# Who computes the low halves of the feed-forward operands: a VectorE subtraction, or a TensorE addition of minus the high half followed by a ScalarE eviction

### What does this kernel compute?

```python
h = _layernorm(x) * (1 + ca) + sa
x = x + ga * mamba(h)          # conv, silu, delta/B/C projections, scan over 2048 steps, out projection
h = _layernorm(x) * (1 + cb) + sb
shared = silu(h @ shared_gate_w) * (h @ shared_up_w) @ shared_down_w      # 256 -> 512 -> 256
x = x + gb * (shared + routed(h))                                         # top 1 of 8 experts
```

### What does the change do?

In the scan's slots, TensorE multiplies the bfloat16 high part by minus the identity and adds the product to the bank that holds the transposed operand; ScalarE then evicts what is left in the bank as the low part. The two VectorE subtractions are gone there. The transposes are written as one accumulation group that stays open. The low x high passes move one slot later: those of the gate stand at the head of the up slot, and those of the down product in the slot after it, before the next tile's transposes. The sum into the residual (RES) moves from slot 8 to slot 9. The steps behind the scan keep their VectorE subtractions.

```diff
-IN_T, IN_HI, IN_LO, GATE, UP, TANH, HID, HID_T, HID_HI, HID_LO, DOWN, RES = 0, 1, 2, 2, 3, 3, 4, 5, 6, 7, 7, 8
+IN_T, IN_HI, IN_LO, GATE, UP, TANH, HID, HID_T, HID_HI, HID_LO, DOWN, RES = 0, 1, 2, 2, 3, 3, 4, 5, 6, 7, 7, 9
...
 # ScalarE, ffn_slot
+                if (u := tile_at(f, j, HID_LO)) is not None:
+                    act.wait_ge(S["ats"], q + u + 1)
+                    nc.scalar.activation(flat(aT[:, u % 2, 1, :, :]), PS[:, 6, :], ACT.Copy).then_inc(S["atl"], 1)
+                if (u := tile_at(f, j, IN_LO)) is not None:
+                    act.wait_ge(S["hts"], q + u + 1)
+                    nc.scalar.activation(flat(hT[:, u % 2, 1, :, :]), PS[:, 2, 0:D], ACT.Copy).then_inc(S["htl"], 1)
...
 # VectorE
+            V.tensor_scalar(nid[:, :], ident, -1.0, None, ALU.mult).then_inc(S["nid"], 1)
...
-            def low_parts(f, j):
-                q = f * U
-                if (u := tile_at(f, j, HID_LO)) is not None:
-                    v.wait_ge(S["atv"], q + u + 1)
-                    V.tensor_tensor(flat(aT[:, u % 2, 1, :, :]), PS[:, 6, :], flat(aT[:, u % 2, 0, :, :]),
-                                    ALU.subtract).then_inc(S["atl"], 1)
-                if (u := tile_at(f, j, IN_LO)) is not None:
-                    v.wait_ge(S["htv"], q + u + 1)
-                    V.tensor_tensor(flat(hT[:, u % 2, 1, :, :]), PS[:, 2, 0:D], flat(hT[:, u % 2, 0, :, :]),
-                                    ALU.subtract).then_inc(S["htl"], 1)
...
                 if s == 0:
                     y_out(f, 1)
+                    last_sum(NC - 2, 0)
...
 # TensorE
+            def turned(bank, n, src, sname):
+                for k in range(n):
+                    last = T.matmul(PS[:, bank, k * P:(k + 1) * P], src[:, k * P:(k + 1) * P], ident, start=(k == 0), stop=False,
+                                    is_transpose=True, skip_group_check=True)
+                last.then_inc(S[sname], 1)
...
+            def take_high_off(bank, high, sname):
+                T.matmul(PS[:, bank, 0:high.shape[1]], nid[:, :], high, start=False, stop=True, skip_group_check=True).then_inc(S[sname], 1)
+
+            def gate_low(f, u):
+                q = f * U
+                pe.wait_ge(S["htl"], q + u + 1)
+                low_passes(PS[:, 4, :], KD, hT[:, u % 2], lambda k: wgu(WSh, k, 0)).then_inc(S["gg"], 1)
...
                 if (u := tile_at(f, j, UP)) is not None:
+                    gate_low(f, u)
...
                 if (u := tile_at(f, j, GATE)) is not None:
                     pe.wait_ge(S["htv"], q + u + 1)
+                    take_high_off(2, flat(hT[:, u % 2, 0, :, :]), "hts")
                     if there(f, u - 1):
                         pe.wait_ge(S["a"], q + u)
-                    product(PS[:, 4, :], KD, hT[:, u % 2], lambda k: wgu(WSh, k, 0), lambda k: wgu(WSl, k, 0),
-                            (S["htl"], q + u + 1)).then_inc(S["gg"], 1)
+                    high_passes(PS[:, 4, :], KD, hT[:, u % 2], lambda k: wgu(WSh, k, 0), lambda k: wgu(WSl, k, 0))
+                if (u := tile_at(f, j, DOWN + 1)) is not None:
+                    pe.wait_ge(S["atl"], q + u + 1)
+                    low_passes(PS[:, 7, D:2 * D], KF, aT[:, u % 2], lambda k: wdn(WSh, k, batch(u))).then_inc(S["y3"], 1)
...
                 if (u := tile_at(f, j, DOWN)) is not None:
                     pe.wait_ge(S["atv"], q + u + 1)
+                    take_high_off(6, flat(aT[:, u % 2, 0, :, :]), "ats")
...
+                    high_passes(PS[:, 7, D:2 * D], KF, aT[:, u % 2], lambda k: wdn(WSh, k, batch(u)),
+                                lambda k: wdn(WSl, k, batch(u)))
```

More of the change, by code:

```diff
@@ L149, in adaln_block @@
         expo = sb("expo", [P, NT])
+        nid = sb("nid", [P, P], BF16)
         at = [0]
@@ L231, in adaln_block @@
                  "rv3 sq3 nm3 n3 h2 h3 ht htv gu sgs a atp atv y3 r3 lgc "
-                 "oh rk pos smx stn sco hs3 xe rt8 lg8 ht5 htv5 gu5 sg5 a5 at5 atv5 y5 yv5 yb5 ysd0 ysd1").split() + [f"xt{i}" for i in range(NBUF)] + [f"xg{i}" for i in range(NBUF)] + [f"cs{i}" for i in range(NCS)] + "pi pv gg atl htl atl5 htl5 rin0 rin1 gat whi wlo wst0 wst1 wrl".split()
+                 "oh rk pos smx stn sco hs3 xe rt8 lg8 ht5 htv5 gu5 sg5 a5 at5 atv5 y5 yv5 yb5 ysd0 ysd1").split() + [f"xt{i}" for i in range(NBUF)] + [f"xg{i}" for i in range(NBUF)] + [f"cs{i}" for i in range(NCS)] + "pi pv gg nid hts ats atl htl atl5 htl5 rin0 rin1 gat whi wlo wst0 wst1 wrl".split()
         S = {n: sem("s_" + n) for n in names}
@@ L1213, in score_end, with last_sum @@
                 V.tensor_scalar(scores(f), scores(f), 0.5, 0.5, ALU.mult, ALU.add).then_inc(S["sco"], 1)
+            def last_sum(f, u):
+                v.wait_ge(S["y3"], f * U + u + 1)
+                V.tensor_tensor(Rt(f, u), Rt(f, u), PS[:, 7, D:2 * D], ALU.add).then_inc(S["r3"], 1)
             def ffn_slot(f, j):
@@ L1229, in ffn_slot @@
                 if (u := tile_at(f, j, RES)) is not None:
-                    v.wait_ge(S["y3"], q + u + 1)
-                    V.tensor_tensor(Rt(f, u), Rt(f, u), PS[:, 7, D:2 * D], ALU.add).then_inc(S["r3"], 1)
-            def low_parts(f, j):
-                q = f * U
-                if (u := tile_at(f, j, HID_LO)) is not None:
-                    v.wait_ge(S["atv"], q + u + 1)
-                    V.tensor_tensor(flat(aT[:, u % 2, 1, :, :]), PS[:, 6, :], flat(aT[:, u % 2, 0, :, :]),
-                                    ALU.subtract).then_inc(S["atl"], 1)
-                if (u := tile_at(f, j, IN_LO)) is not None:
-                    v.wait_ge(S["htv"], q + u + 1)
-                    V.tensor_tensor(flat(hT[:, u % 2, 1, :, :]), PS[:, 2, 0:D], flat(hT[:, u % 2, 0, :, :]),
-                                    ALU.subtract).then_inc(S["htl"], 1)
+                    last_sum(f, u)
             def slot(c, n, j):
@@ L1246, in slot @@
                     scan_tile(c, j)
-                low_parts(c - 1, j)
                 if n is not None:
@@ L1617, in transposes, with high_passes, low_passes, product @@
                 last.then_inc(S[sname], 1)
[L1619 to L1628, removed]
+            def high_passes(o, n, lhs, wh, wl):
+                for k in range(n):
+                    T.matmul(o, lhs[:, 0, k, :], wh(k), start=(k == 0), stop=False)
+                    T.matmul(o, lhs[:, 0, k, :], wl(k), start=False, stop=False)
+            def low_passes(o, n, lhs, wh):
+                for k in range(n):
+                    last = T.matmul(o, lhs[:, 1, k, :], wh(k), start=False, stop=(k == n - 1))
+                return last
+            def product(o, n, lhs, wh, wl):
                 for k in range(n):
@@ L1651, in ffn_slot @@
                         pe.wait_ge(S["htl"], q + u)
-                    transposes(2, Ht(f, u), "ht")
+                    turned(2, KD, Ht(f, u), "ht")
                 if (u := tile_at(f, j, UP)) is not None:
+                    gate_low(f, u)
                     if n is not None and j - 1 in ITEM_AT[c]:
@@ L1669, in ffn_slot @@
                     pe.wait_ge(S["htv"], q + u + 1)
+                    if f == 0 and u == 0:
+                        pe.wait_ge(S["nid"], 1)
+                    take_high_off(2, flat(hT[:, u % 2, 0, :, :]), "hts")
                     if there(f, u - 1):
                         pe.wait_ge(S["a"], q + u)
-                    product(PS[:, 4, :], KD, hT[:, u % 2], lambda k: wgu(WSh, k, 0), lambda k: wgu(WSl, k, 0),
-                            (S["htl"], q + u + 1)).then_inc(S["gg"], 1)
+                    high_passes(PS[:, 4, :], KD, hT[:, u % 2], lambda k: wgu(WSh, k, 0), lambda k: wgu(WSl, k, 0))
+                if (u := tile_at(f, j, DOWN + 1)) is not None:
+                    pe.wait_ge(S["atl"], q + u + 1)
+                    low_passes(PS[:, 7, D:2 * D], KF, aT[:, u % 2], lambda k: wdn(WSh, k, batch(u))).then_inc(S["y3"], 1)
                 if (u := tile_at(f, j, HID_T)) is not None:
@@ L1677, in ffn_slot @@
                         pe.wait_ge(S["atl"], q + u)
-                    a_transposes(u % 2, "atp")
+                    turned(6, KF, av[:, u % 2, :], "atp")
                 if (u := tile_at(f, j, DOWN)) is not None:
                     pe.wait_ge(S["atv"], q + u + 1)
+                    take_high_off(6, flat(aT[:, u % 2, 0, :, :]), "ats")
                     if there(f, u + 1):
                         pe.wait_ge(S["lgc"], q + u + 2)
-                    else:
+                    if there(f, u - 1):
                         pe.wait_ge(S["r3"], q + u)
-                    product(PS[:, 7, D:2 * D], KF, aT[:, u % 2], lambda k: wdn(WSh, k, batch(u)),
-                            lambda k: wdn(WSl, k, batch(u)), (S["atl"], q + u + 1)).then_inc(S["y3"], 1)
+                    high_passes(PS[:, 7, D:2 * D], KF, aT[:, u % 2], lambda k: wdn(WSh, k, batch(u)),
+                                lambda k: wdn(WSl, k, batch(u)))
             def slot(c, n, j):
@@ L1826, in end_step @@
                         pe.wait_ge(S["sc"], NC * NTILE)
```

(2 more changed lines are left out.)

### Where does the old version spend its time?

One profiled execution on the slowest core, in us unless ns is written; L12 is line 12 of the kernel. 1 busy time (PEld: TensorE's weight loads), 2 busy tenths in 40 slices (PEclk: granted clock), 3 DMA queues, 4 the chain that ended last, 5 costly groups with the idle time before them and its releaser, 6 DMA issues.

```text
span 762.3 us, 11063 instructions
## 1 busy us (share of the span) xinstructions
PE 600.8 (79%) x3187; PEld 356.5 (47%) x3232; DVE 559.7 (73%) x1130; ACT 336.7 (44%) x704; POOL 425.7 (56%) x431
## 2 busy tenths in 40 slices
PE   2577046787778768998678879989869999999994
PEld 1443033444333224454344545656546666666662
DVE  4657569897887787888989997756964666666663
ACT  0233345667754556647655347245213333333330
POOL 1103717674589846997566678151017766666622
PEclk9599557999888689999999999999989999999998
DMA  6801102322356644456476545972214222222310
GB/s 164 253 1 40 47 0 83 96 75 92 94 155 205 199 128 139 134 160 195 138 232 195 181 167 183 406 321 84 84 44 136 91 84 87 76 84 89 85 41 9
DMA packets 58157, 96.76 MB, mean 127 GB/s; under 512 B 11976, under 2 KB 29651, under 8 KB 56980
## 3 DMA queue, kind: packets, MB, share of 16 engines
q1 hardware_dynamic: 49540, 81.32, 32.8%
q0 software_dynamic: 5616, 14.43, 6.5%
q10 hardware_dynamic: 2944, 0.30, 0.3%
HBM read 70.58 MB, written 26.35 MB: 127 GB/s over the span
## 4 chain that ended last, share of the span: by engine, by line
PE 48%; DVE 20%; issue 13%; POOL 8%; ACT 5%; DMA 2%; SPq 2%; DVEq 0%; POOLq 0%; ACTq 0%
PE PS L1631 9%; PE PS L1632 8%; PE PS L1630 8%; PE PS L1573 5%; DVE WR L1180 5%; PE PS L1637 3%; DVE PS L1173 3%; POOL WR L566 3%; PE PS L1616 2%; PE PS L1516 2%; PE PS L1564 2%; PE PS L1508 2%; POOL tmp L527 2%; SPq L395 1%; PE PS L1624 1%
## 5 line engine op out<-in xcount | busy, mean ns | idle before, releaser
L566 POOL TENSOR_TENSOR WR<-WR 128x512 f32<-128x512 f32 x96 | 123.8, 1293 | 75.4 <-DVE WR L1180 69.2
L1180 DVE TENSOR_TENSOR_SCAN WR<-WR,PS 128x512 f32<-128x512 f32 x96 | 122.9, 1280 | 15.5 <-issue 5.4
L1573 PE MATMUL PS<-WR,CST 128*128 128x512 f32 x192 | 110.5, 659 | 2.9 <-POOL WR L566 2.6
L797 ACT ACTIVATE WR<-H,WR 128x512 f32<-128x512 f32 x96 | 68.6, 716 | 41.3 <-DVE WR L1180 41.0
L1564 PE MATMUL PS<-WR 96*128 96x512 bf16 x96 | 40.5, 424 | 58.3 <-DVE WR L1180 56.7
L1446 DVE TENSOR_TENSOR av<-sg,PS 128x512 f32<-128x512 f32 x39 | 26.8, 688 | 64.6 <-ACT sg L952 64.6
L612 POOL DMA_INDIRECT H<-xs,idin x39 | 39.5, 1012 | 60.5 <-DVEq L1355 48.9
L629 POOL DMA_INDIRECT out<-yb,idout x39 | 39.3, 1009 | 51.0 <-DVE yb L1460 31.8
L1173 DVE TENSOR_TENSOR PS<-H,PS 128x512 f32<-128x512 f32 x96 | 65.7, 684 | 0.0
L952 ACT ACTIVATE sg<-PS 128x512 f32<-128x512 f32 x39 | 23.3, 597 | 85.6 <-PE PS L1632 85.6
L1631 PE MATMUL PS<-WR,hT 128*128 x156 | 59.4, 381 | 1.2 <-issue 0.2
(11 more groups left out here) (259 smaller groups left out, 1539.4 us busy)
## 6 DMA issues: line engine op xcount, KB each, us to landing
WR<-crows SPq DMA_DIRECT2D x64, 192.0 KB, 3.3
WR<-wsp SPq DMA_DIRECT2D x8, 1536.0 KB, 14.2
WR<-crows SPq DMA_DIRECT2D x64, 128.0 KB, 3.2
WR<-in_L_ffn_gate_up_proj SPq DMA_DIRECT2D x32, 256.0 KB, 3.3
wsp<-yb SPq DMA_DIRECT2D x24, 256.0 KB, 2.0
wsp<-WR SPq DMA_DIRECT2D x24, 256.0 KB, 2.1
WR<-crows SPq DMA_DIRECT2D x64, 64.0 KB, 3.5
WR<-in_L_ffn_down_proj SPq DMA_DIRECT2D x16, 256.0 KB, 3.0
```

The source lines that it names most:

```text
L566: nc.gpsimd.tensor_tensor(g[:, k % 2, :], hs[:, k % NH, :], cs[:, k % NCS, :], ALU.mult).then_inc(S["g"], 1)
L797: nc.scalar.activation(dA[:, k % 2, :], dl(c, X), ACT.Exp, scale=Apar[:, i:i + 1]) \
L1180: V.tensor_tensor_scan(hs[:, k % NH, :], dA[:, k % 2, :], PS[:, i % 2, :], state[:, i:i + 1], ALU.mult, ALU.add).then_inc(S["sc"], 1)
L1573: T.matmul(PS[:, 3, :], ident, g[:, (c * NTILE + i) % 2, :], start=(i in (0, NA)), stop=(i in (NA - 1, NTILE - 1))).then_inc(S["y"], 1)
```

### How long did it take before?

| | |
|---|---|
| median of 3 runs | 762.43 us (761.95 to 764.49) |
| profiled execution: its time / its span | 764.13 us / 762.3 us |
| PE busy | 600.8 us (79%) |
| DVE busy | 559.7 us (73%) |
| POOL busy | 425.7 us (56%) |
| ACT busy | 336.7 us (44%) |
| chain that ended last | PE 48%, DVE 20%, issue 13%, POOL 8%, ACT 5% |

### What did the forecast say?

VectorE and TensorE were taken to share the pace, differing by stretch. About 4 us at chunk ends plus 5 in chunk 3, less 1 early in chunk 2 and 1 for start and drift: 762.4 - 7 = 755.4 us, range 748.0 to 764.0.

### Faster or slower?

Run time went up by 2.8%.

The changed kernel took 784.62 us (median; 781.2 to 786.08), against 762.43 us before: 1.028 times as long, 95% interval 1.024 to 1.032. VectorE lost its subtractions, and the kernel became 22 us slower.

The account below looks back on a forecast made before the run.

Parts of the forecast that it names:

- the price of the moved passes: Scan slots: the down product's low passes move into the slot already holding gate, transposes and the scan's projections; no size given.
- its rival: TensorE limits most slots, moved low passes delay tanh and logits, 6 us of matmuls paid in full: 768 us; slower, chance 0.18.
- Removed work: Scan slots: 17 subtractions of 666 ns and 19 of 398 ns, 18.9 us of VectorE, the most that can be won.
- 4 at the ends of chunks: Last slots of chunks 1 and 2 are VectorE's: about 4 us come back, nearly the whole of their subtractions.
- 5 in chunk 3: Eight tiles save 1.06 us each of VectorE, 8.5 us, of which 5 us survives TensorE's longer slots.
- the reading of busy shares: VectorE and TensorE share the pace, the mix differing by stretch; in chunk 3 VectorE is busy 18.89 of 20 us, TensorE 15.90.
- Added matmuls: On TensorE, a 512-column and a 256-column matmul cost about 0.32 us a tile, some 6 us in all.
- ScalarE should bear them: ScalarE gets as many evictions as TensorE gets matmuls; busy 10 to 14 of 20 us, it should bear them.
- nothing, or up to 1 us lost: Early chunk 2: removing the subtraction only lengthens VectorE's 1.23 us router wait; added matmuls over five tiles lose up to 1 us.

### Why was the prediction wrong?

**The main cause.** The forecast was 755.4 us, with 764.0 us as the top of its range, and the kernel took 784.6 us. The step that failed first is the price of the moved passes: the forecast mentioned those of the down product, left those of the gate to its rival, and gave neither a term in its sum. The change moves the gate's two low passes from the end of the gate's slot to the head of the up slot. ScalarE's tanh then waits for them, the eviction of PSUM bank 5 (projections and convolutions of the next chunk) stands behind the tanh in ScalarE's order, and TensorE's up product waits for that eviction: seven times, 9.1 us in all, where the kernel before had no such wait. With that eviction put ahead of the tanh and nothing else altered the kernel took 775.1 us, 9.5 us less. With the two low passes back in their slot it took 772.1 us, 12.5 us less. With the new order of passes kept and the subtractions given back to VectorE it still took 780.7 us, against 764.1 us for the kernel before on that chip: the order alone costs 16.6 us, a good half of it in the same waits for bank 5 (9.4 us). Moving the down product's passes and the residual's sum back as well brought 772.1 to 768.9 us. The order, not the arithmetic, is about three quarters of the loss of 22.2 us: 16.6 us with the subtractions kept on VectorE, or 15.8 us as the difference between 784.6 and 768.9 us.

**Removed work: right in size, wrong in worth.** The subtractions were 18.9 us of VectorE, and the forecast let some 9 us of them reach the end, 4 at the ends of chunks and 5 in chunk 3. With all of them gone, the matmuls left out and the low parts a mere second copy of the high parts, the kernel took 761.7 us, 3 us less than the kernel before beside it (764.6 us). In its trace only 0.4 us of that lie in the scan's slots with the feed-forward in them, and chunk 3 was 0.6 us shorter (80.12 against 80.71 us) in place of 5. The step that failed is the reading of busy shares: VectorE at 18.9 of 20 us and TensorE at 15.9 was taken to mean that VectorE sets the pace. But each of the two waits for the other: in the kernel before, between 185 and 490 us, TensorE waited 45.7 us for scans ahead of its broadcasts of B, and VectorE 31.0 us for the router's result, the summed states and the output projection. With the subtractions gone the latter became 43.6 us: two thirds of what was freed, 12.6 us, turned into waits for TensorE.

**Added matmuls: sized rightly, charged too much.** The forecast put them at 6 us of TensorE work, and charged 1 us of time for them early in chunk 2 and some of the 3.5 us that it took off chunk 3's gain. The price of one was right (0.21 us from start to start for 512 columns), but put into the old kernel alone they left the time where it was, 764.2 against 764.6 us (ratio 0.9985 to 1.0021); the trace of that kernel has its scans with the feed-forward 2.0 us longer.

**"ScalarE should bear them", the evictions: this step failed.** It was judged by its busy time, 10 to 14 of 20 us. The evictions did fit, as the 761.7 us show. What didn't fit was waiting for the take-off matmuls in between: in the old order, with both, the kernel took 768.9 us, 4.8 us more than the kernel before beside it, and without the matmuls 3 us less than its own: 7 to 8 us apart, of which 5.6 us stand in the scan's slots of the two traces, although the matmuls alone cost nothing measurable. At one place early in chunk 2 of the slower one's trace ScalarE stands idle for 3.01 us ahead of a low eviction, and a silu, two table loads of 1.28 us, a decay and the next low part come late, ahead of which VectorE is idle for 1.33 us and TensorE for 2.11 us. The first 15 slots of chunk 2, where this stands, hold 3.2 of the 5.6 us (59.79 against 56.57 us). That such waits make up the rest is argued from that place and not shown; the waits were not removed one by one, since the eviction may not read a bank that TensorE is still adding to. The Trainium skill, page "PSUM — Partial Sum Buffer", section "PSUM bank collisions raise a hardware error", says that two engines must be kept apart by semaphores on a bank; no run here shows a collision.

**Early chunk 2: "nothing, or up to 1 us lost".** The first 15 slots of chunk 2 lost 7.4 us (57.14 to 64.58 us), and its last nine, where 2 of the 4 us at the chunks' ends were to be won, lost 5.0. The forecast saw rightly that the hidden operand's subtraction only filled a wait for the router, and that freeing it would lengthen that wait. It did not follow the router's own chain backwards: in one cycle of three slots there, from the scan of one slot to the copy of the logits, 5.00 us became 7.20 us. Of the 2.20 us, 1.32 are the wait for bank 5, 0.43 the two low passes at the head of the slot, and 0.45 TensorE's later start of the projection ahead of it, 0.64 us after the scan's start in place of 0.19.

**The way to the other side was named in kind and not in size.** The rival had the low passes delay the tanh and the logits, as they did, but it came to 768 us, the price of the added matmuls in full, which cost at most 2 us; no term stood for what waits behind the tanh. The measured time is 16.6 us above even this rival.

**What stays open.** In the first 15 slots of chunk 2 the granted clock was 1.00 before and after, so their 7.4 us owe nothing to it. In its last nine slots, which lost 5.0 us, it was 0.96 before and 0.84 after, with TensorE busy for 27.6 of 38.8 and 32.3 of 43.8 us; how much of that loss is the clock's was not separated. Of the 16.6 us of the order, some 7 are outside the waits for bank 5 and were followed in one cycle only. In chunk 3, where no bank 5 eviction exists, the kernel with the evictions reordered was still 1.7 us shorter than the changed one, so single stretches of single traces are good to about 2 us.

### What carries over to other kernels?

When a stage's last pass moves to a later slot, list what each engine issues in order behind the instruction that waits for it, and who needs those: here a tanh that waited 3.05 us for TensorE held up the eviction of an unrelated bank, and TensorE stopped for it. An engine with room by its busy share need not have room for a wait in the middle of its queue. Put evictions that free a bank ahead of those that wait on fresh work, and before taking work off a busy engine look at what it does in the next wait: two thirds of this gain went straight into a wait that already existed.

### What was not expected of the hardware?

Nothing in the way of a new behaviour. The accumulating matmul on top of float32 transposes cost what a plain bfloat16 matmul costs: 377 ns from start to end for 512 columns, as the 0.38 us of the gate's passes. Matmuls of 256 columns added ahead of every gate and down product, 53 of them, left the kernel's time unchanged within 0.2%.
